# Products without a reader in TensorE's waits of a two-layer attention and expert kernel

### What is the reference?

```python
x = x + _L0_xattn_ref(_layernorm(x), ctx_2048, ctx_2048, ...)   # first attention
x = x + _L0_ffn_ref(_layernorm(x), ...)    # 8 experts, hidden size up to 1408, up to 2 per token
x = x + _L1_xattn_ref(_layernorm(x), ctx_2048, ctx_2048, ...)   # second attention
x = x + _L1_ffn_ref(_layernorm(x), ...)    # 64 experts of size 64, 8 per token, and a shared one

def _L1_xattn_ref(q, k, v, Wq, Wk, Wv, Wfc, bfc):
    # 32 heads of 8 features, 8 groups of keys and values
    ...
    score = jnp.einsum('bhqd,bhkd->bhqk', qh, kh) / math.sqrt(HEAD_DIM)
    attn = jax.nn.softmax(score, axis=-1)
    out = jnp.einsum('bhqk,bhkd->bhqd', attn, vh)
    ...
    return out @ Wfc.T + bfc

def _L1_ffn_ref(h, gate_w, gu_w, dp_w, ...):
    logits = x @ gate_w.T
    topv, topi = jax.lax.top_k(logits, TOP_K)
    rw = jax.nn.softmax(topv, axis=-1)     # routing weights
    ...
    inter_w = silu(gate) * up * W
    out = jnp.einsum('nei,ehi->nh', inter_w, dp_w)
    ...
```

### Which lines change?

A helper `keep` issues products of the identity with the second attention's output weights (float32). Their results go into PSUM regions that a later product starts anew, and nobody reads them. It is called at six places: 15 products of 512 columns ahead of the first experts, 22 ahead of the second attention's first transposes, 4 after its first queries, 5 of 256 columns ahead of each `turn_maxima` but the first, 6 or 2 of 512 ahead of each batch's first `by_key`, and 6 ahead of the routing transposes. In `turn_maxima` and `by_key` waits are reordered so that the wait which guards the PSUM region comes ahead of `keep`, and the wait for VectorE's result behind it.

```diff
--- before.py
+++ after.py
@@ -718,6 +718,11 @@
             pe.wait_ge(k_vs, 1)
 
 
+            def keep(where, times):
+                for _ in range(times):
+                    pe.matmul(where, ident, wfT[:].rearrange("p k n -> p (k n)")[:, 0:where.shape[-1]],
+                              start=True, stop=True)
+
             def ffn_step(i):
                 units = [(w, c) for w in range(2) for c in range(HC)]
 
@@ -771,6 +776,7 @@
                         turn_output(0)
                 turn_output(1)
 
+            keep(bank[2][:, :], 15)
             pe.wait_ge(r_mark, 7)
             pairs_used = pe.value_load(used[0:1, 0:1], min_val=MIN_PAIRS, max_val=NP)
             with pe.Fori(0, NP) as i:
@@ -815,18 +821,21 @@
                           start=True, stop=True).then_inc(b_s, 1)
 
             def turn_maxima(b):
+                pe.wait_ge(b_ql, GH * min(b + 2, B))
+                if b > 0:
+                    keep(bank[7][:, D:2 * D], 5)
                 pe.wait_ge(b_ms, 2 * b + 2)
-                pe.wait_ge(b_ql, GH * min(b + 2, B))
                 for c in range(GC):
                     mm = pe.transpose(bank[7][:, D + c * P:D + (c + 1) * P], mhl[:, c, :].bitcast(F32), ident)
                 mm.then_inc(b_mt, 1)
 
             def by_key(b, u):
                 g = TURNS[u]
-                if u == 0:
-                    pe.wait_ge(b_sm, GC * (b + 1))
                 if b > 0 or u > 1:
                     pe.wait_ge(b_e, GROUPS * b + u - 1)
+                if u == 0:
+                    keep(bank[2][:, :], 2 if b > 0 else 6)
+                    pe.wait_ge(b_sm, GC * (b + 1))
                 pe.matmul(bank[2 + u % 2][:, :], km[b % SETS][:, g // GPC, g % GPC, :],
                           qs[b % SETS][:, g // GPC].rearrange("p j q -> p (j q)"), start=True, stop=True).then_inc(b_st, 1)
 
@@ -905,8 +914,10 @@
                     by_key(t + 1, 0)
                     by_key(t + 1, 1)
 
+            keep(bank[2][:, :], 22)
             turn_rows(0)
             queries(0)
+            keep(bank[2][:, :], 4)
             turn_rows(1)
             for u in range(GROUPS):
                 score(0, u)
@@ -968,6 +979,7 @@
             for h in range(2):
                 pe.wait_ge(m_xl[h], 1)
                 gate_up(0, 0, h)
+            keep(bank[0][:, :], 6)
             pe.wait_ge(m_mark, 2)
             for b in range(B):
                 mm = pe.transpose(bank[b // 4][0:R2, (b % 4) * P:(b % 4 + 1) * P], rw[:, b, :], ident)
```

### What does the profiler show before the change?

One profiled execution on the slowest core, in us unless ns is written; L12 is line 12 of the kernel. 1 busy time (PEld: TensorE's weight loads), 2 busy tenths in 40 slices (PEclk: granted clock), 3 DMA queues, 4 the chain that ended last, 5 costly groups with the idle time before them and its releaser, 6 DMA issues.

```text
span 669.6 us, 8447 instructions
## 1 busy us (share of the span) xinstructions
PE 565.9 (85%) x2746; PEld 451.9 (67%) x2746; DVE 377.2 (56%) x807; ACT 206.6 (31%) x409; POOL 86.5 (13%) x99
## 2 busy tenths in 40 slices
PE   5886398989989256788886869999999999999996
PEld 4744297989989133345442748888888888888885
DVE  4969201010111378787673647676766776777675
ACT  4742032222222115554544421222222222222221
POOL 5000441222230571211100100000000000000000
PEclk9998599999999657997889879999999999999999
DMA  9313627575660120000020043433333333333431
GB/s 306 137 64 149 244 56 249 171 237 199 218 213 12 37 58 10 9 8 9 10 78 0 1 110 103 115 113 110 110 110 110 110 110 110 110 110 110 113 106 64
DMA packets 28038, 71.87 MB, mean 107 GB/s; under 512 B 5100, under 2 KB 16556, under 8 KB 26994
## 3 DMA queue, kind: packets, MB, share of 16 engines
q1 hardware_dynamic: 22386, 64.01, 30.0%
q0 software_dynamic: 2496, 4.67, 3.0%
q10 hardware_dynamic: 3136, 2.95, 1.3%
HBM read 62.88 MB, written 7.48 MB: 105 GB/s over the span
## 4 chain that ended last, share of the span: by engine, by line
PE 69%; DVE 18%; DMA 4%; issue 4%; ACT 4%; SPq 0%; DVEq 0%; POOL 0%; ACTq 0%; POOLq 0%
PE bank L944 26%; PE bank L955 13%; PE bank L740 9%; PE bank L751 9%; DVE mxs L1493 3%; PE bank L830 2%; DVE qs L1484 2%; PE bank L802 2%; PE bank L813 1%; DMA xs<-rows_x,rowi 1%; ACT qs L1125 1%; DMA X<-in_x 1%; DVE qs L1509 1%; DVE X L1467 1%; PE bank L849 1%
## 5 line engine op out<-in xcount | busy, mean ns | idle before, releaser
L944 PE MATMUL bank<-xts,pws 128*128 128x512 f32 x792 | 190.4, 389 | 2.9 <-DVE sg L1629 2.9
L944 PEld LDWEIGHTS bank<-xts,pws 128*128 128x128 f32 x792 | 148.5, 188 | 34.4 <-DVE sg L1629 3.7
L955 PE MATMUL bank<-its,pws 128*128 128x512 f32 x396 | 100.5, 389 | 0.6 <-DVE its L1638 0.6
L955 PEld LDWEIGHTS bank<-its,pws 128*128 128x128 f32 x396 | 74.3, 188 | 16.4 <-DVE its L1638 1.0
L740 PE MATMUL bank<-xsT,ew 128*128 128x192 f32 x352 | 74.3, 337 | 8.0 <-DVE xsT L1441 8.0
L1096 ACT ACTIVATE hh<-bank,ew 128x192 f32<-128x192 f32 x88 | 37.0, 421 | 117.5 <-PE bank L740 117.5
L751 PE MATMUL bank<-hh,ew 128*128 128x192 f32 x352 | 72.4, 330 | 0.0
L1588 DVE TENSOR_TENSOR pws<-pw,pws 128x768 fp32r<-128x768 f32 x33 | 31.6, 958 | 65.6 <-ACT pws L1179 65.5
L1179 ACT ACTIVATE pws<-pw 128x768 fp32r<-128x768 f32 x33 | 27.9, 846 | 129.8 <-DMA pw<-in_pairs 129.8
L740 PEld LDWEIGHTS bank<-xsT,ew 128*128 128x128 f32 x352 | 61.1, 196 | 9.5 <-issue 5.0
L1204 ACT ACTIVATE sg<-bank 128x512 f32<-128x512 f32 x66 | 38.9, 591 | 75.5 <-PE bank L944 75.5
(11 more groups left out here) (229 smaller groups left out, 561.6 us busy)
## 6 DMA issues: line engine op xcount, KB each, us to landing
ew<-in_experts SPq DMA_DIRECT2D x8, 2822.5 KB, 10.9
wb<-rwT_d SPq DMA_DIRECT2D x66, 256.0 KB, 4.2
pw<-in_pairs SPq DMA_DIRECT2D x33, 384.0 KB, 3.3
slot_y<-yg SPq DMA_DIRECT2D x1, 3456.0 KB, 13.5
slot_y<-ys ACTq DMA_DIRECT2D x16, 96.0 KB, 5.4
xs<-rows SPq DMA_DIRECT2D x12, 96.0 KB, 11.3
rows_x<-XN SPq DMA_DIRECT2D x2, 512.0 KB, 3.1
qs<-qs SPq DMA_DIRECT2D x8, 128.0 KB, 2.3
```

What stands on the lines that cost most here:

```text
L944: mm = pe.matmul(bank[4 + 2 * n + h][:, :], pws[a][:, w, at:at + P], xts[x][:, k, h * HALF:(h + 1) * HALF], start=(k == 0 and (a, x) == PA ...
L955: mm = pe.matmul(bank[2 * n + h][:, :], pws[a][:, w, at:at + P], its[x][h][:], start=False, stop=stop and (a, x) == PASSES[-1], skip_group ...
```

### What were the times without the change?

| what | before |
|---|---|
| median of 3 runs | 672.72 us (672.26 to 678.45) |
| profiled execution: its time, its span | 671.42 us, 669.6 us |
| TensorE busy, share of the span | 565.9 us, 85% |
| VectorE, ScalarE, GpSimd busy | 377.2, 206.6, 86.5 us |
| mean granted TensorE clock | 0.934 |
| granted clock 222 to 224, 224 to 256, 264 to 304 us | 0.56; 0.50 nearly throughout; 1.00 |
| granted clock 312 to 320, 360 to 368, 368 to 376 us | 0.64, 0.85, 0.72 |
| granted clock 386 to 392 us | 0.50 to 0.52 |
| TensorE's waits for turned queries (L830) and split maxima (L821), second attention | 10.2 and 9.5 us |
| TensorE's wait ahead of the routing transposes (L973) | 3.1 us |
| first 8 records of line 740, first and last pass of the expert loop | 2.92 and 1.56 us |

### What did the forecast say?

The chain was taken to run through VectorE, a gather and TensorE's short answers, with TensorE waiting. Terms of +4, +3.5, +8, about -4 and +1 sum to +12.5 us: 685 us, range 672 to 697.

### Faster or slower?

Run time went up by 3.2%.

The changed kernel takes 697.40 us (median of 4 runs, 695.69 to 700.67); runs of the kernel before, taken beside it, have a median of 675.59 us. The ratio is 1.0323, with a 95% interval of 1.0272 to 1.0375: slower by about 22 us. The profiled execution took 695.69 us with a span of 693.9 us, 24.3 us more than the span before. Of the kernel before, the profiled execution (671.42 us) lies 4.2 us under the median of its runs, so differences between traces show somewhat more loss than the medians do. The granted clock rose, from a mean of 0.934 to 0.966, and TensorE is busy for 631.2 instead of 565.9 us.

The account below looks back on a forecast made before the run.

Parts of the forecast that it names:

- Attention's start: Ahead of the second attention: 22 products end 8 us late, full clock and VectorE's full queue return perhaps 4.5; net +3.5 us.
- Ahead of the first experts: Before the first experts: fifteen products end 6 us late, less some 2 us from a full-clock first pass; net +4 us.
- The steps: Later attention batches: by_key about 1.2 us later, seven times, +8 us; holding the clock returns about 4 us.
- Routing: At the routing transposes: products overrun their 3.1 us by 2, the transposes regain 1; +1 us.
- The other side: Whole attention: VectorE-bound steps have slack, full clock returns more than overruns cost, 663 us; faster by over 1% 0.12.

### Why the direction was right and the size too small

The forecast was 685 us, 12.5 above the 672.7 us of the kernel before, with a range up to 697; the measured time is 697.4 us, about 22 us above the median of the runs beside it. The forecast's reasons were that TensorE runs in order, that each product costs about 0.88 us at full clock, and that the counts are too high for the waits. These held; of its four terms two came out about as forecast, and two, the attention's start and the routing, were much too small. The main cause of the slowdown is the overrun, and the largest part of it is the 22 products ahead of the second attention: TensorE worked on them until 247.5 us, while VectorE had the rows for the next transposes ready at 235.9 us; in the traces 9.6 of 24.3 us stand there. With these products and the 4 behind them taken out of the changed kernel it took 684.64 us; put alone into the kernel before they made it slower by 1.39% (0.59 to 2.19%).

Point by point:

- **Attention's start, forecast +3.5 us, measured +9.6 us from the experts' end to the second batch's scores by key (`by_key`). This is the step that failed most.** The forecast set the 22 products against a wait of 11.35 us, with part of the overrun returned by the full clock. Three numbers were off. It let the products begin when the experts' last product ended, and they began 3.3 us later, a time that the profile gives as "issue", in which it shows nothing that TensorE waited for. The unused passes of the experts' loop lie between the two in its program; that they take this time is not shown. It priced 22 products at 19 us, and they took 20.8, since the granted clock was only 0.66 from 228 to 232 us. So the transposes came 24.0 us after the experts' end instead of 11.35, 12.7 us late and not 8. And by the second batch 3.1 us were returned, not 4.5. The forecast had no term for the 4 products after the first queries and the 6 ahead of the first batch's by-key scores. The 4 took 3.60 us, and the transposes behind them came 0.75 us after their rows were ready. The 6 took 7.66 us, mostly at half clock, where before a wait of 3.24 us stood; yet by the second batch they returned most of what they cost, as the stretch is 62.2 us with them and 62.8 us in the kernel that has the 22 and 4 products alone; without those 26 but with the 6 it is 53.8 us, where it was 52.6 before.
- **Ahead of the first experts, forecast +4 us, measured +4.8.** The 15 products ran from 67.5 to 83.6 us in a wait that ended at 77.55 us in the trace before; the experts then took 1.2 us less, with their first pass at full clock. Without these products the changed kernel took 693.55 us, 3.9 us less, with an interval that does not exclude none; but counted from the end of the key copies to the end of the experts, four traces with the 15 take 155.0 to 156.1 us and three without any 150.4 to 151.4 us.
- **The steps, forecast +8 for the overrun and -4 for the clock, measured +4.1 together.** A step took 14.6 instead of 13.5 us, 1.1 us more where about 1.2 was forecast; there was no slack behind the late scores. That the sum fits is partly luck. By an estimate from the start times of the by-key scores, where five steps of 14.6 us and one of 13.5 stand against 13.5 and 12.2, the overruns cost about 7 us; the clock gave back nearly 3, nearly all of it in the one step that took 15.9 us before. Both are less than forecast. With these products alone taken out of the changed kernel six steps took 79.7 instead of 86.6 us, at full clock nearly throughout, so the clock needed no such help in that run.
- **Routing, forecast +1 us, measured about +5.8 from there to the end. This step failed too.** Its two parts held: the overrun was 1.9 us where 2 was forecast, and the transposes and the four zero products behind them gained 0.7 us where 1 was. What lies behind them was put at nothing. TensorE, done earlier, stood idle longer ahead of the second experts' loop (6.3 instead of 2.9 us), the loop's first 12 products took about 5.5 instead of 3.0 us, with the clock at 0.50 from 420 to 424 us, and the loop in all took 2.8 us more. The remaining 1.7 us are a slower transfer in that one execution. In all eight traces the two go together: where the zero products took 3.7 us, the wait behind them was 4.4 to 6.3 us and the 12 products took 4.4 to 5.5 us; where they took 5.3 or 5.5 us, the wait was 2.9 or 3.0 us and the 12 products took 3.0 us. That the one makes the other is argued from this, not shown by a run of its own. Taking out the six products alone shortened the changed kernel by about 3 us, with overlapping intervals; the overrun went, and the loop still began slowly.
- **The other side, that the clock returns more than the overruns cost,** did not come about with these counts, but it does with smaller ones: 7, 7, 3, 3, 1 or 2, and 3 products at the same places made the kernel faster than before by 0.66% (0.20 to 1.11%), with a mean granted clock of at least 0.954 where the kernel before has at most 0.936. So it is the number of products that costs, and not their presence. How much of this gain comes from the reordered waits, which no run has by themselves, is not shown.

On the price: 12 float32r products of 512 columns take 2.72 us in the loop of the second experts, 0.23 us each, and a float32 one takes 0.86 to 0.88 us. The Trainium skill, page "FP8 and Floating Point Precision", section "TensorE Precision Notes", says that true float32 goes through the array in four passes; the trace agrees, with a ratio of about 3.8. On the clock: before the change it was at 0.50 after the wait of 11.35 us at the attention's start. The Trainium skill, page "TensorE: Matmul & The Clock Gate", section "Why this matters for your kernels", advises against idle gaps of TensorE between bursts of products, because the clock falls back; the trace agrees with that 0.50. With the smaller counts, where the clock was 1.00 from 230 to 238 us, the stretch from the experts' end to the second batch took 51.25 instead of 52.60 us.

### What carries over to other kernels?

Count filler products by the wait's length, from the moment at which the engine really gets to them, at the clock that it has then, and leave the last of them well ahead of the awaited result: what runs past that result is paid by everything behind it on an engine that runs in order, here 10.2 us for the 22 and 4 products alone. A clock that is held up at one place may shorten work there, lengthen the next wait and be lost behind it. Test such a change group by group, since the whole can be slower by 3% while the same places with fewer products are faster by 0.66%.

### What was not expected of the hardware?

The granted clock fell without a long idle stretch: in the changed kernel TensorE was busy for 1.56 us from 256 to 260 us and 2.58 us from 260 to 264 us, and the six products at 263.55 us then took 7.66 us, about 1.3 each, with the clock at 0.50 from 264 to 268 us (window: its us, then busy us of TensorE, weight loads, VectorE, ScalarE, GpSimd with instructions, granted clock, DMA share, GB/s):

```profile
256.00:260.00 4.00, 1.56 (x4) 0.62 (x4) 3.79 (x8) 1.16 (x4) 1.02 (x2) 1.00 0.14 33
260.00:264.00 4.00, 2.58 (x7) 1.67 (x8) 3.86 (x10) 0.00 (x0) 0.00 (x0) 0.68 0.00 0
264.00:268.00 4.00, 4.00 (x6) 1.54 (x5) 3.38 (x10) 1.58 (x2) 0.00 (x0) 0.50 0.01 2
```

The pause between the experts' last product and the first filler was there in each of the six traces with fillers ahead of the attention, 3.34 to 3.65 us long. And the half-clock step of the attention before is not in every kernel without products in the steps: of three such traces, each of another kernel, two have one step of 15.9 us, and the third has none above 14.8 us.
